# Weighing and adding the gathered expert rows head by head instead of two heads at a time

**Profile.** The page is one execution under the profiler, slowest core; times in us unless marked ns, Lnnn a source line. Parts: engine busy times, 40 slices in busy tenths (PEclk is TensorE's granted clock), DMA queues, the critical chain, the costliest instruction groups (busy, mean ns, idle before and its releaser), DMA issues.

```text
span 12199.4 us, 91808 instructions
## 1 busy us (share of the span) xinstructions
PE 4942.7 (41%) x25608; PEld 2508.3 (21%) x25608; DVE 6881.6 (56%) x22792; ACT 2406.5 (20%) x3237; POOL 8021.2 (66%) x8232
## 2 busy tenths in 40 slices
PE   6788416771474077713670367513660000110000
PEld 3433202320232034212330123202230000100000
DVE  5456685558765965587549556486559200383001
ACT  3253203240132032401230132301230000000000
POOL 0000276776767767777677777777677777777776
PEclk8797657795686577856685677756775555555555
DMA  2202002200120032101200212001200000000000
GB/s 44 35 8 31 7 19 42 47 18 18 23 41 17 15 50 44 18 17 26 41 17 13 39 29 45 19 17 23 40 17 13 20 13 13 17 19 15 13 13 15
DMA packets 439128, 296.40 MB, mean 24 GB/s; under 512 B 190700, under 2 KB 400044, under 8 KB 438380
## 3 DMA queue, kind: packets, MB, share of 16 engines
q1 hardware_dynamic: 175032, 154.61, 7.5%
q0 software_dynamic: 262144, 134.74, 6.6%
q10 hardware_dynamic: 1440, 1.18, 0.0%
HBM read 204.96 MB, written 6.72 MB: 17 GB/s over the span
## 4 chain that ended last, share of the span: by engine, by line
POOL 60%; issue 20%; DMA 8%; PE 7%; DVE 4%; ACT 1%; SPq 0%; ACTq 0%; POOLq 0%; DVEq 0%
POOL got L180 60%; DMA got<-in_L_ffn_expert_v,expert 7%; PE ps L1410 1%; PE ps L1393 1%; PE ps L1358 1%; DVE a_part L1514 1%; PE ps L488 0%; PE ps L601 0%; PE ps L613 0%; ACT a_ex L1459 0%; PE ps L358 0%; PE ps L766 0%; PE ps L1396 0%; PE ps L1430 0%; DVE ln_stats L340 0%
## 5 line engine op out<-in xcount | busy, mean ns | idle before, releaser
L180 POOL DMA_INDIRECT got<-in_L_ffn_expert_v,expert x8192 | 8012.4, 978 | 4148.1 <-issue 2410.2
L199 DVE TENSOR_TENSOR got<-got,wt 128x1024 f32<-128x1024 f32 x256 | 314.9, 1230 | 2460.6 <-DMA got<-in_L_ffn_expert_v,expert 2456.1
L1459 ACT ACTIVATE a_ex<-ps 128x1024 f32<-128x1024 f32 (+2 forms) x1408 | 1319.2, 964 | 1242.9 <-PE ps L1393 868.5
L1514 DVE TENSOR_REDUCE a_part<-ps 128x1 f32<-128x512 f32 (+3 forms) x2304 | 1367.0, 640 | 324.8 <-PE ps L1358 317.7
L1786 PE MATMUL ps<-ident,merged 128*128 128x128 f32 x128 | 36.0, 390 | 3518.6 <-DVE merged L203 2300.0
L1358 PE MATMUL ps<-a_ka,a_qa 96*128 96x512 bf16 (+11 forms) x3584 | 1026.3, 370 | 680.0 <-DVE a_part L1514 350.2
L1393 PE MATMUL ps<-a_qa,a_ka 99*128 99x512 bf16 (+12 forms) x3584 | 877.5, 337 | 32.9 <-DMA a_qa<-a_mt 20.3
L1410 PE MATMUL ps<-a_ex,a_va 128*32 128x512 f32 (+3 forms) x5632 | 749.0, 605 | 60.2 <-ACT a_ex L1459 59.7
L1786 PEld LDWEIGHTS ps<-ident,merged 128*128 128x128 f32 x128 | 20.7, 192 | 3536.1 <-DVE merged L203 2147.5
L1618 PE MATMUL ps<-p_keys,p_hT 32*128 32x256 f32 x1024 | 118.6, 602 | 1341.3 <-ACT p_score L1638 1334.8
L1358 PEld LDWEIGHTS ps<-a_ka,a_qa 96*128 96x128 bf16 (+3 forms) x3584 | 336.0, 103 | 1272.3 <-DVE a_part L1514 688.0
(11 more groups left out here) (317 smaller groups left out, 9588.8 us busy)
## 6 DMA issues: line engine op xcount, KB each, us to landing
got<-in_L_ffn_expert_v,expert POOLq DMA_INDIRECT x8192
a_qa<-a_parts SPq DMA_DIRECT2D x288, 128.0 KB, 6.4
a_ka<-a_parts SPq DMA_DIRECT2D x288, 128.0 KB, 7.7
e_w<-in_L_ffn_W SPq DMA_DIRECT2D x64, 128.0 KB
e_w<-in_L_ffn_W SPq DMA_DIRECT2D x8, 1024.0 KB
p_wi<-in_L_ffn_W_inT SPq DMA_DIRECT2D x12, 256.0 KB
p_wo<-in_L_ffn_W_outT SPq DMA_DIRECT2D x12, 256.0 KB
x<-in_L_attn_x SPq DMA_DIRECT2D x2, 1024.0 KB
```

The costliest lines, as they stand in the source:

```text
L180: pool.indirect_dma_start(self.got[slot][:, j, :], None, self.a["L3_ffn_expert_v"], bass.IndirectOffsetOnAxis(self.expert[:, i, col:col + ...
L199: dve.tensor_tensor(rows, rows, self.wt[:, i % RING, HG * part:HG * part + HG, :].rearrange("p h k -> p (h k)") .unsqueeze(2).broadcast_to ...
L1459: act.activation(ex[:, 2 * (n // 2 % 2) + pair, :, 0:width], ps[:, 2 * (n % 2):2 * (n % 2) + 2, 0:width], ACT.Exp, scale=0.25).then_inc(s[ ...
L1514: dve.tensor_reduce(dst, bank, AX.X, ALU.max).then_inc(s["freed"], 1)
```

**Starting point.**

| | before |
|---|---|
| median time | 12153.09 us |
| the profiled execution's own time | 12201.4 us |
| its span | 12199.4 us |
| busy: POOL, DVE, PE, ACT | 8021.2, 6881.6, 4942.7, 2406.5 us |
| busy in the gathers on POOL (L180, 8192 of them) | 8012.4 us |
| busy in the products (L199) and sums (L203) on DVE, 256 each | 314.9 and 480.1 us |
| POOL's idle time before gathers: issue; L1722 (indices); landings | 2410.2; 1462.2; 275.7 us |
| chain that ended last | POOL 60%, issue 20%, DMA 8%, PE 7%, DVE 4%, ACT 1% |

**Computes.**

```python
def _L3_ffn_ref(x, W_in, keys_a, keys_b, u_shared, expert_v, W_out, ln_w, ln_b):
    h = (x @ W_in.T).reshape(B, T, H, HD)
    ...
    top_scores, top_pos = jax.lax.top_k(prod_s_flat, K)
    top_expert_idx = jnp.take_along_axis(prod_i_flat, top_pos, axis=-1)
    top_weights = jax.nn.softmax(top_scores, axis=-1)
    sel_v = expert_v[top_expert_idx]
    activation = jax.nn.sigmoid(jnp.einsum('bthd,d->bth', h, u_shared))[..., None]
    weighted_v = jnp.einsum('bthk,bthkd->bthd', top_weights, sel_v)
    expert_out = activation * weighted_v
    merged = expert_out.reshape(B, T, Dm)
    proj = merged @ W_out.T
    ...
```

**Patch.** VectorE's one product of 128x1024 elements becomes two of 128x512, one for each head, issued one behind the other without a wait between them; its one sum over 16 rows for two heads becomes two sums of one head each, and each sum waits for its own product. The last sum tells that the buffer is free, as the one sum did.

```diff
-        dve.tensor_tensor(rows, rows, self.wt[:, i % RING, HG * part:HG * part + HG, :].rearrange("p h k -> p (h k)")
-                          .unsqueeze(2).broadcast_to([P, RG, HD]), ALU.mult).then_inc(s["rows_weighed"], 1)
-        dve.wait_ge(s["rows_weighed"], n + 1)
+        for h in range(HG):
+            own = rows[:, KP * h:KP * (h + 1), :]
+            dve.tensor_tensor(own, own, self.wt[:, i % RING, HG * part + h, :].unsqueeze(2).broadcast_to([P, KP, HD]),
+                              ALU.mult).then_inc(s["rows_weighed"], 1)
         d0 = HD * HG * part
-        dve.tensor_reduce(self.merged[:, layer % 2, t, d0:d0 + HD * HG].rearrange("p (h d) -> p h d", d=HD),
-                          rows.rearrange("p (h k) d -> p h d k", k=KP), AX.X, ALU.add).then_inc(s["rows_used"], 1)
+        for h in range(HG):
+            dve.wait_ge(s["rows_weighed"], HG * n + h + 1)
+            last = dve.tensor_reduce(self.merged[:, layer % 2, t, d0 + HD * h:d0 + HD * (h + 1)],
+                                     rows[:, KP * h:KP * (h + 1), :].rearrange("p k d -> p d k"), AX.X, ALU.add)
+        last.then_inc(s["rows_used"], 1)
         self.sums += 1
```

**Forecast.** The prediction took the kernel to be bound from 1440 us on by GpSimd's stream of gathers. It summed 128 x 0.53 + 128 x 0.27 = 102 us saved and forecast 12055 us, range 12012 to 12110 us.

**Outcome.** New time over old: 0.998, so close to no change.

The changed kernel takes 12130.01 us (median of 20 runs, 12119.52 to 12142.39) beside 12153.11 us for the kernel before (20 runs): a ratio of 0.998, 95% interval 0.9973 to 0.9986. It is faster, by 23 us, and lies outside the range of the prediction.

The account below looks back on a forecast made before the run.

Parts of the forecast that it names:

- VectorE's work is off the path and only its hold on the gathers counts: From 1440 us on: VectorE's sums are off the path; its product reaches it through gathers, costing a held gather 0.98 us.
- the gather slips in between two products: At the two 128x512 products: a gather caught in the first ends 0.82 us after that one's end, despite the second.
- what one caught unit saves: In a unit whose gather starts 0.12 us in: the gather ends at 1.51 us instead of 2.04, saving 0.53 us.
- the term for the units behind other work of VectorE: Half of the 256 units, at random phase: mean hold falls from about 0.6 to 0.35 us, counted as 128 x 0.27.
- the term for the units that start straight after their landing: The other half of the 256 units: each has a gather caught 0.12 us in and saves 0.53 us, 128 x 0.53.

**Why the prediction was right in its mechanism and wrong in its size.**

**The cause.** From 1440 us on the kernel waits for GpSimd's stream of 8192 gathers. A VectorE product of two SBUF operands that starts some 0.05 us or more ahead of a gather holds that gather up: it then ends about 0.8 us after the product does, or, if the product is split, after the half that it met. With the products split alone, and nothing else, a kernel of 12199.51 us took 12135.63 us; with the sums split alone it took 12192.98 us, within the noise. So the gain is in the products. With the product replaced by a one-operand sum of the same length it took 12069.14 us: 130 us were there to be had, and the split took half of them. In the measured comparison, where the kernel before takes 12153.11 us, less was there: a trace of the kernel before beside such a time (12155.64 us) shows 75.9 us of hold, one of the changed kernel 46.0 us, and the 30 us between them answer to the 23 and 32 us that the change gave in two comparisons.

**What the prediction had right.** That VectorE's work is off the path and only its hold on the gathers counts: VectorE got 30 us busier (products 314.9 to 332.5, sums 480.1 to 492.9 us) and the kernel faster. That the gather slips in between two products: one that starts 0.07 us after them ended 1.51 us after their start, just as predicted (0.69 + 0.82), instead of 2.04. In some 6 of the 256 units it did not and lost over 0.8 us. So what one caught unit saves was right too: units straight after their landing that were caught lost 1.0 us each with the whole product and 0.45 to 0.5 us with the split one, where a saving of 0.53 us was predicted.

**Right in part by luck** is the term for the units behind other work of VectorE: 128 of them, whose mean hold was to fall from 0.6 to 0.35 us, 35 us in all. (The difference of these two is 0.25 and not the 0.27 that the sum used, which is 2 to 3 us of it; neither was worked out from a row.) The traces show some 157 such units, which lost 61 to 69 us before and 37 to 39 us with split products, 23 to 31 us less. That is a mean of about 0.4 us before and 0.24 us after: more units than predicted, and less saved in each.

**The step that failed** is the term for the units that start straight after their landing, 128 times 0.53 us, 68 us: its count. Two things were wrong with it.

- *One row stood for all of them.* Half of the 256 units were put here, each of them caught in full, from one row near the end in which a gather takes 1.92 us. The trace that the prediction had read holds 99 such units, and they lost 61.7 us, some 60 caught of 99. Summed over all 256 units instead of carried on from one, the products of that trace hold gathers up by 129.6 us and not by the 202 that the prediction's terms imply (128 x 0.98 + 128 x 0.6). The rest of the 279 us that the gathers of that trace lost belongs to other VectorE work: the kernel with the one-operand sum in the product's place still has 138 us of it (7871.7 us busy in the gathers, less 8192 x 0.944), 132 of them in gathers that start during some other VectorE operation on two tensors.
- *The traced execution was not like the timed ones.* It took 12201.4 us, the median was 12153.09 us. The 48 us between them stood in the table and were passed over. As far as the traces of two later comparisons show, they are the very thing that the change acts on. A product starts when its unit's last gather has landed, some 2.3 to 2.65 us after that gather's start, and gathers start every 1.25 us: two of them later is 2.50 us. Where the lag is under 2.45 us the product is some 0.05 us or more ahead of the next gather and holds it up by 1.0 us; from 2.475 us on the product starts at most 0.03 us ahead of that gather, or after it, and the gather loses nothing. In a trace of the kernel before with a median lag of 2.44 us 57 of 100 units were caught, in one with 2.52 us 14 of 102. In the comparison that counted, the changed kernel's trace has a lag of 2.52 us, and its 99 units of this kind lost 7.9 us: there was hardly anything left to gain in them. At a lag of 2.52 us these units lost 14.7 us in the kernel before and 8.0 us in the changed one, a gain of 7 us where 68 were predicted; at 2.44 us they lost 57.4 us before and 23.5 us with the products split, a gain of 34.

With 7 us for these units and 23 us for the others the sum is 30 us; the comparison in which both kernels were traced measured 32.

**The port.** The Trainium skill, page "SBUF — State Buffer", section "Who interferes with whom", says that a VectorE instruction with two SBUF inputs contends with a GpSimd instruction that reads SBUF, that the port pair they share is an exclusive lock, with the order of issue deciding who is blocked, and that a VectorE instruction with at most one SBUF input, outside its two-port modes, does not contend. The runs agree: a gather that starts just behind a product of two SBUF operands took up to 1.99 us, one behind a one-operand sum of the same elements 0.94 us, one behind a product with an operand in PSUM 0.94 us, and a product that starts 0.08 us after a gather left it at 0.94 us. They do not show that a gather which comes first blocks the product: that product took its usual 1.23 us. That it is the gather's read of its indices that is held up is argued, not shown.

**What stays open.** Why landings come 0.08 us later in one comparison than in another. The DMA packets of the gathers took longer there (8.4% of the engines' span against 6.6%), which would make the landings later; what makes the packets longer, and whether it is the chip, is not shown. Nor is it on record where the first trace was taken; its lag (2.44 us) and its packets (6.6%) are those of the comparison with 12199.51 us. No time of the whole change was taken where the kernel before takes 12199 us; the split of the products alone gave 64 us there. A small sum put ahead of each product, which starts it 0.20 us later, did not help where the lag was 2.50 us already (12169.28 beside 12157.48 us), and it was not tried where the lag is 2.44 us.

**What to carry to other kernels.**

Before a trace is read, set its execution's own time beside the median: a gap as large as the effect in question means that the trace may show another case of it. Where two engines meet once in each round of a loop, sum what they lose over all rounds, and sort it by the phase at which they meet, before carrying on from one row. Here an operation of two SBUF operands beside gathers from GpSimd was cheaper in two short pieces (64 us of 12199.51), and a sum of one operand in its place cost the gathers nothing; that does not hold for every operation of one operand, as the copy below shows.

**What the runs showed of the hardware that was not expected.**

The same kernel took 12153 to 12160 us in three comparisons and 12199.51 us in a fourth, with the granted clock the same (0.661 and 0.662 in two traces of it). In a trace of it beside either time (12198.52 and 12155.64 us) the landing lag differs by 0.08 us in 2.5, and the hold by 50 us (126.3 against 75.9 us). Of these, 43 us are lost by the units that start straight after their landing (57.4 against 14.7 us), as the lag moves the product across the start of a gather. So the kernel is faster where the packets of its own gathers take longer (62 ns against 49). The edge is sharp: units with a lag of 2.425 to 2.45 us lost 1.04 us each, those of 2.475 to 2.50 us nothing.

A copy holds gathers up as well, with one operand. In the trace of the kernel before a copy of 2048 numbers from SBUF to SBUF, on a single partition:

```profile
7459.74 1.22 DVE L1259 COPY a_qf<-a_va 1x2048 f32<-1x2048 f32 x1
7460.10 1.67 POOL L180 DMA_INDIRECT got<-in_L_ffn_expert_v,expert  x1 [0.31 <-issue]
```

The gather that starts 0.36 us into it ends 0.81 us after its end, as behind the products.
